# Channel-major input and output, two states in one scan, and the FFN block added into the output by DMA

**Profiler page.** How to read it: one execution, slowest core, us unless ns; L and a number is a source line. 1 busy time by engine, 2 the same in 40 slices (tenths; PEclk the granted TensorE clock), 3 DMA queues, 4 the chain that set the end, 5 groups by cost and what they waited for, 6 DMA issues and landing times.

```text
span 4323.4 us, 76248 instructions; the slowest of 8 cores (4303.6 to 4323.4 us)
## 1 busy us (share of the span) xinstructions
PE 4012.2 (93%) x20224; PEld 1954.6 (45%) x20224; DVE 3886.7 (90%) x3369; ACT 2616.6 (61%) x4677; POOL 3798.1 (88%) x3054
## 2 busy tenths in 40 slices
PE   3788877699999999999999999999999999999999
PEld 2333433344544445444544445444454445544444
DVE  3898887699999999999999899899999999999997
ACT  4998876666547664466546665476654765445542
POOL 2888787699989998999989999899989999899997
PEclk9999998899999999999999999999999999999999
DMA  6998999977887778877798678887788777886776
GB/s 204 291 282 260 307 292 302 264 179 177 228 223 198 185 180 235 231 184 188 192 245 212 169 193 215 225 200 180 186 230 225 189 182 191 224 204 149 173 186 170
DMA packets 620396, 924.42 MB, mean 214 GB/s; under 512 B 109216, under 2 KB 371648, under 8 KB 615360
## 3 DMA queue, kind: packets, MB, share of 16 engines
q1 hardware_dynamic: 553872, 681.97, 51.6%
q0 software_dynamic: 64512, 234.91, 29.4%
q10 hardware_dynamic: 1584, 2.65, 0.2%
HBM read 566.78 MB, written 117.70 MB: 158 GB/s over the span
## 4 chain that ended last, share of the span: by engine, by line
PE 33%; DVE 22%; issue 16%; DMA 11%; POOL 10%; ACT 4%; SPq 2%; DVEq 1%; ACTq 0%; POOLq 0%
PE ps_f L443 29%; DVE ps_h L679 18%; POOL Bu L785 7%; DMA acc<-w_t 7%; ACT wr L584 2%; PE ps_z L413 2%; DMA ld<-w 2%; DVE w_t L700 1%; POOL acc L808 1%; ACT ps_h L618 1%; PE ps_m L394 1%; SPq L831 1%; DMA wr<-scr_w 1%; POOL acc L800 1%; DMA idf<-identf 1%
## 5 line engine op out<-in xcount | busy, mean ns | idle before, releaser
L785 POOL TENSOR_TENSOR Bu<-u,bct 128x512 f32<-128x512 f32 x2048 | 2396.6, 1211 | 221.5 <-DVE ps_h L679 181.7
L679 DVE TENSOR_TENSOR_SCAN ps_h<-ps_h,st,Bu 128x512 f32<-128x512 f32 x1536 | 1903.6, 1276 | 98.0 <-POOL Bu L785 52.6
L443 PE MATMUL ps_f<-hid,wr 128*128 128x512 bf16 x8192 | 1862.1, 385 | 133.7 <-ACT wr L584 107.2
L443 PE MATMUL ps_f<-xn,wr 128*128 128x512 bf16 x8192 | 1848.8, 383 | 117.4 <-ACT wr L584 79.2
L618 ACT ACTIVATE ps_h<-delta,negA 128x512 f32<-128x512 f32 x2048 | 1331.4, 682 | 504.1 <-DVE w_t L700 309.2
L443 PEld LDWEIGHTS ps_f<-hid,wr 128*128 128x128 fp8e4 x8192 | 804.9, 99 | 1095.7 <-issue 212.6
L443 PEld LDWEIGHTS ps_f<-xn,wr 128*128 128x128 fp8e4 x8192 | 792.1, 98 | 1113.6 <-issue 230.7
L700 DVE TENSOR_TENSOR w_t<-ps_h,bct 128x1024 f32<-128x1024 f32 x768 | 940.6, 1225 | 96.9 <-DMA acc<-w_t 16.0
L802 POOL TENSOR_TENSOR acc<-acc,w_t 128x1024 f32<-128x1024 f32 x288 | 677.6, 2353 | 23.7 <-DMA acc<-w_t 18.3
L679 DVE TENSOR_TENSOR_SCAN ps_h<-ps_h,Bu 128x512 f32<-128x512 f32 x512 | 601.7, 1215 | 56.6 <-POOL Bu L785 38.2
L602 ACT COPY st<-ps_h 128x2 f32<-128x2 f32 x768 | 119.3, 155 | 824.1 <-DVE w_t L700 537.6
(11 more groups left out here) (66 smaller groups left out, 1358.2 us busy)
## 6 DMA issues: line engine op xcount, KB each, us to landing
acc<-w_t POOLq DMA_DIRECT2D x448, 512.0 KB, 6.7
wr<-scr_w SPq DMA_DIRECT2D x896, 256.0 KB, 4.1
ld<-w SPq DMA_DIRECT2D x129, 512.0 KB, 8.4
ld<-x SPq DMA_DIRECT2D x98, 512.0 KB, 4.8
hid<-w SPq DMA_DIRECT2D x64, 512.0 KB, 8.0
scr_w<-wr SPq DMA_DIRECT2D x128, 256.0 KB, 9.3
xz<-x SPq DMA_DIRECT2D x128, 256.0 KB, 6.8
scr_z<-xz SPq DMA_DIRECT2D x128, 256.0 KB, 5.5
```

Of the source, the lines that this page charges most:

```text
L443: ins = pe.matmul(ps_f[:, b * 512:(b + 1) * 512], wslot(m)[:, i * 128:(i + 1) * 128], rhs, start=(i == 0 and (j < NJ or q == 0)), stop=(i ...
L679: dve.tensor_tensor_scan(bank, bank, Bu[:, b * TT:(b + 1) * TT], first, ALU.mult, ALU.add).then_inc(s_scan, 1)
L785: pool.tensor_tensor(Bu[:, b * TT:(b + 1) * TT], u_t[:, :], bct[:, n * TT:(n + 1) * TT], ALU.mult).then_inc(s_Bu, 1)
```

**Old kernel.**

- time, median of three runs: 4326.89 us (4318.3 to 4939.2)
- the profiled execution: its time, its span: 4324.42 us, 4323.4 us
- spans of the eight cores: 4303.6 to 4323.4 us
- TensorE busy: 4012.2 us (93%)
- VectorE busy: 3886.7 us (90%)
- GpSimd busy: 3798.1 us (88%)
- ScalarE busy: 2616.6 us (61%)
- DMA queues, share of sixteen engines: hardware, software (adding DMAs): 51.6%, 29.4%
- DMA packets: all, under 2 KB: 620396, 371648

**Reference program.**

```python
# x: [16, 2048, 2048] fp32, N = 16 states, R = 128, hidden 8192
xn = layernorm(x)
# SSM block
xz = einsum('btd,rd->btr', xn, W_xproj)          # 128 + 16 + 16 rows
delta = softplus(einsum('btr,dr->btd', xz[..., :R], W_dt) + b_dt)
dA = exp(delta[..., None] * -exp(A_log))
Bu = delta[..., None] * B[:, :, None, :] * xn[..., None]
h_t = dA_t * h_(t-1) + Bu_t                      # over 2048 times, 16 states a channel
y_t = sum_n(h_t * C_t)
ssm = y + xn * D_param
# FFN block, weights by their sign
hidden = relu(einsum('bsd,hd->bsh', xn, sign(up_w)) * up_scale)
ffn = einsum('bsh,dh->bsd', hidden, sign(down_w)) * down_scale * output_scale
out = x + ssm + ffn
```

**Change tried.**

- x is also given channel-major (`xt`), and the output is channel-major and turned on the host. All fp32 transposes go, and the buffer that they used in PSUM becomes a third one for the FFN.
- One scan covers two states (1024 columns). dA is zero in the first column of each state, and ScalarE puts the first state of a stage, dA times the carried state plus Bu, into Bu there. Bu is made for two states by one instruction.
- The products go into groups of 2048 columns, in a ring of two. From the second stage on two groups are added by DMAs of 1 MB, and the third is halved by GpSimd and added by one of 512 KB.
- xn * D_param + x is one instruction of VectorE. GpSimd adds the two halves of y to it, and the block is stored into the output. ScalarE scales the FFN block, and a DMA adds it to the output in DRAM.

The diff is cut. A line of "..." stands for lines left out, among them the lines removed from the vector and GpSimd programs, which are in the code above.

```diff
-LA = 4
-LB = 4
+LB = 3
+NFB = 3
...
-    out_d = dram("out", [B_CORE * T, D], F32, "ExternalOutput")
+    cv_d = dram("cvals", [128, 5], F32, "ExternalInput")
+    xt_d = dram("xt", [D, B_CORE * T], F32, "ExternalInput")
+    out_d = dram("out", [D, B_CORE * T], F32, "ExternalOutput")
     scr_w = dram("scr_w", [UPT, 128, 2048], FP8, "Internal")
     scr_x = dram("scr_x", [NT, 4, 128, NDC * 128], BF16, "Internal")
     scr_bc = dram("scr_bc", [NT, 32 * TT], BF16, "Internal")
-    scr_z = dram("scr_z", [B_CORE * T, D], F32, "Internal")
...
-        w_t = sb("w_t", [128, 3 * 2 * TT], F32)
-        acc = sb("acc", [128, 2 * 4 * TT], F32)
-        Bu = sb("Bu", [128, LB * TT], F32)
+        w_t = sb("w_t", [128, 2 * 2048], F32)
+        acc = sb("acc", [128, 2 * 2048], F32)
+        Bu = sb("Bu", [128, LB * 1024], F32)
         delta = sb("delta", [128, 2 * TT], F32)
-        u_t = sb("u", [128, TT], F32)
+        u_t = sb("u", [128, 2 * TT], F32)
         xc = sb("xc", [128, 2 * TT], BF16)
         ld = sb("ld", [128, NLD * 1024], F32)
         xnt = sb("xnt", [128, 2 * 512], BF16)
-        dx = sb("dx", [128, TT], F32)
-        xz = sb("xz", [128, TT], F32)
+        xq = sb("xq", [128, 2 * TT], F32)
         zf = sb("zf", [128, 2 * TT], F32)
-        f_t = sb("f", [128, TT], F32)
+        dA0 = sb("dA0", [128, 2 * N], F32)
...
-        ps_h = pst("ps_h", [128, LA * 512], F32)
-        ps_f = pst("ps_f", [128, 2 * 512], F32)
+        ps_h = pst("ps_h", [128, 2 * 1024], F32)
+        ps_f = pst("ps_f", [128, NFB * 512], F32)
         ps_m = pst("ps_m", [128, 512], F32)
-        ps_z = pst("ps_z", [128, 512], F32)
...
+        def group_free(G):
+
+            s, i = divmod(G, 3)
             if s < NDC:
...
+                return (s_padd, 4 * s + 2 * i + 2) if i < 2 else (s_acc0, 2 * s + 1)
             return s_dadd[i], 16 * (s - NDC + 1)
...
-                s, o = divmod(h - 43, 32)
-                if o == 0 and 0 <= s < STEPS:
-                    if s < NDC:
-                        pe.wait_ge(s_acc0, s + 1)
-                    else:
-                        pe.wait_ge(s_halves, s - NDC + 1)
-                    pe.wait_ge(s_dx, s + 1)
-                    pe.wait_ge(*z_free)
-                    src = [dx[:, :]] + [aslot(s)[:, i * TT:(i + 1) * TT]
-                                        for i in range(4 if s < NDC else 2)]
-                    for i, a in enumerate(src):
-                        for b in range(4):
-                            ins = pe.matmul(ps_z[:, b * 128:(b + 1) * 128],
-                                            a[:, b * 128:(b + 1) * 128], idf[:, :],
-                                            start=(i == 0 and b == 0),
-                                            stop=(i == len(src) - 1),
-                                            is_transpose=True, skip_group_check=True)
-                    ins.then_inc(s_zT, 1)
-                    z_free = (s_zadd, s + 1)
...
-                for s in f_trans_at.get(h, ()):
-                    pe.wait_ge(s_f, s + 1)
-                    pe.wait_ge(*z_free)
-                    for b in range(4):
-                        ins = pe.matmul(ps_z[:, b * 128:(b + 1) * 128],
-                                        f_t[:, b * 128:(b + 1) * 128],
-                                        idf[:, :], start=True, stop=True, is_transpose=True)
-                    ins.then_inc(s_fT, 1)
-                    z_free = (s_oadd, s + 1)
...
+                        act.wait_ge(s_dA, 3 * PPS * (s - 1))
                     act.activation(dslot(s), ps_m[:, :], AF.Exp,
                                    bias=bdt_sb[:, c:c + 1]).then_inc(s_sp, 1)
                     act.wait_ge(s_sp, s + 1)
                     act.activation(dslot(s), dslot(s), AF.Ln, bias=1.0).then_inc(s_delta, 1)
+                    if s // NDC % SEQ:
+                        act.wait_ge(s_delta, s + 1)
+                        act.activation(dA0[:, (s % 2) * N:(s % 2 + 1) * N],
+                                       negA[:, c * N:(c + 1) * N], AF.Exp,
+                                       scale=dslot(s)[:, 0:1]).then_inc(s_dA0, 1)
...
-                    act.activation(dx[:, :], xslot(s), AF.Identity,
-                                   scale=dpar_sb[:, s % NDC:s % NDC + 1]).then_inc(s_dx, 1)
...
+                if o == 0 and 0 <= P < NP + 2:
                     if P >= 2:
                         act.wait_ge(s_w, P - 1)
-                        if carries((P - 2) // 128):
-                            act.wait_ge(s_st, carry_no(2 * (P - 2) + 1))
+                    if P >= 2 and carries((P - 2) // 128):
+                        col = 2 * (P - 2) % (NDC * N)
+                        act.copy(st[:, col:col + 2],
+                                 by_state(pair_bank(P - 2))[:, :, TT - 1]).then_inc(s_st, 1)
...
                     for e in range(2):
-                        a = (2 * P + e) % LA
-                        col = (s % NDC) * N + n + e
-                        act.activation(ps_h[:, a * 512:(a + 1) * 512], dslot(s), AF.Exp,
+                        col = 2 * P % (NDC * N) + e
+                        act.activation(pair_bank(P)[:, e * TT + 1:(e + 1) * TT],
+                                       dslot(s)[:, 1:TT], AF.Exp,
                                        scale=negA[:, col:col + 1]).then_inc(s_dA, 1)
+                    act.copy(by_state(pair_bank(P))[:, :, 0], cv_sb[:, 3:5]).then_inc(s_dA, 1)
+                    if s // NDC % SEQ:
+                        k, c = divmod(s, NDC)
+                        if j == 0:
+                            act.wait_ge(s_u, s + 1)
+                            act.wait_ge(s_cp, carried_steps(s))
+                        if c == 0 and j in (0, 4):
+                            act.wait_ge(s_bct[j // 2], 16 * (k + 1))
+                        for e in range(2):
+                            n = 2 * j + e
+                            o = P % LB * 1024 + e * TT
+                            act.activation(Bu[:, o:o + 1], bct[:, n * TT:n * TT + 1], AF.Identity,
+                                           scale=uslot(s)[:, 0:1],
+                                           bias=dA0[:, (s % 2) * N + n:(s % 2) * N + n + 1]
+                                           ).then_inc(s_put, 1)
...
-                        act.activation(f_t[:, :], ps_f[:, b * 512:(b + 1) * 512], AF.Identity,
-                                       scale=dsos[:, c:c + 1]).then_inc(s_f, 1)
+                        act.activation(zslot(s), ps_f[:, b * 512:(b + 1) * 512], AF.Identity,
+                                       scale=dsos[:, s % NDC:s % NDC + 1]).then_inc(s_f, 1)
...
-                g, o = divmod(h, 2)
-                if o == 0 and 0 <= g < NPOS:
-                    s, n = divmod(g, N)
+                P, o = divmod(h, 4)
+                if o == 0 and 0 <= P < NP:
+                    s, j = divmod(P, PPS)
                     k, c = divmod(s, NDC)
-                    dve.wait_ge(s_dA, g + 1)
-                    dve.wait_ge(s_Bu, g + 1)
-                    first = 0.0
+                    b = P % LB
+                    dve.wait_ge(s_dA, 3 * P + 3)
+                    dve.wait_ge(s_Bu, P + 1)
                     if k % SEQ:
...
+                        dve.wait_ge(s_put, N * (carried_steps(s) - 1) + 2 * j + 2)
+                    bank = pair_bank(P)
+                    dve.tensor_tensor_scan(bank, bank, Bu[:, b * 1024:(b + 1) * 1024], 0.0,
                                            ALU.mult, ALU.add).then_inc(s_scan, 1)
...
+                    if j < 2:
+                        to = aslot(s)[:, j * 1024:(j + 1) * 1024]
+                        if j == 0 and s >= 2:
+                            dve.wait_ge(s_y, s - 1)
+                    else:
+                        i = j // 2 - 1
+                        to = gslot(s, i)[:, j % 2 * 1024:(j % 2 + 1) * 1024]
+                        if j % 2 == 0 and 3 * s + i >= 2:
+                            dve.wait_ge(*group_free(3 * s + i - 2))
+                    if c == 0 and j in (0, 1, 4):
+                        if k == 0:
+                            dve.wait_ge(s_bct[{0: 1, 1: 3, 4: 5}[j]], 16)
+                        elif j != 1:
+                            dve.wait_ge(s_bct[{0: 1, 4: 3}[j]], 16 * (k + 1))
+                    dve.wait_ge(s_scan, P + 1)
+                    dve.tensor_tensor(to, bank, bct[:, (16 + 2 * j) * TT:(18 + 2 * j) * TT],
+                                      ALU.mult).then_inc(s_w, 1)
+
+                s, o = divmod(h - 26, 32)
+                if o == 0 and 0 <= s < STEPS:
+                    c = s % NDC
+                    dve.wait_ge(s_xc[s % 2], 16 * (s // 2 + 1))
+                    dve.wait_ge(s_xt[s % 2], 16 * (s // 2 + 1))
+                    dve.scalar_tensor_tensor(tslot(s), xslot(s), dpar_sb[:, c:c + 1], tslot(s),
+                                             ALU.mult, ALU.add).then_inc(s_t, 1)
+
+                s, o = divmod(h - 33, 32)
```

(185 more changed lines are left out.)

160 lines of the change are left out of this document (47 added, 113 removed).

**Forecast.** GpSimd, needing 475 us, was taken to bound a steady stage at 490 to 500 us. About 12 us less in each of seven stages and 20 in the first: 4326.9 less 105 gives about 4222 us, range 4110 to 4350.

**Outcome.** Slower: a run takes 4.2% more time than it did.

The changed kernel took 4511.16 us (median of ten runs), against 4359.7 us for the kernel before beside it. The ratio is 1.0416, with a 95% interval of 1.0393 to 1.0439: 4% slower. The comparison leaves disturbed executions out, in which the cores of one die run long, so it differs a little from the quotient of the medians. The profiled execution of the changed kernel has a span of 4515.2 us.

The account below looks back on a forecast made before the run.

Parts of the forecast that it names:

- VectorE's fused multiply-add: Steady stages, each step: one fused multiply-add, estimated at 0.7 to 1.2 us, replaces two 512-column adds of 0.68 us each.
- The scan: VectorE: two scans of 1.24 us become one of 2.3 us, saving about 0.15 us, 128 times a stage.
- TensorE lost its transposes: Steady stages: all fp32 transposes go, some 36 us a stage off 499 us busy, leaving about 463 us plus few waits.
- The first stage: First of the stages: 20 us less, as it drops 512-byte rows while its DMA is full.
- GpSimd, expected to need 475 us a stage and to set the step: Steady stages: GpSimd gains nothing and needs 475 us, so with some idle time a stage is 490 to 500 us.
- The wait for the 1 MB adding DMA: VectorE wants the buffer back after about 9.5 us; landing estimated at 9 to 10 us, costing 1 to 2 us in some steps.
- The way named as the strongest to a slower kernel: 1 MB adding DMA late every step, holding VectorE 3 us or more, 112 steps: about 4430 us; slower by over 2%: 0.13.
- The "tiny instructions" of ScalarE: ScalarE gets about 24 tiny instructions a step, but is busy only 287 us of 510; no cost was given.

**Why the prediction was wrong.**

The forecast was 4222 us, 2.4% faster, in a range of 4110 to 4350. It came out at 4511 us, 4.2% slower.

- **The step that failed: VectorE's fused multiply-add, put at 0.7 to 1.2 us.** It took 3.78 us on average. It was costed as work alone, for which the shortest run, 1.07 us, is an upper bound, and not as an instruction that must wait for GpSimd. It reads both xn and x from SBUF; the scans and products of the steady stages that it stands among, and both adds that it replaced, have one input in PSUM. This is the main cause. With that one instruction left out the kernel ran at 0.98 of the time before, instead of 1.04. With a plain add of the same two SBUF inputs it stayed at 1.04. With the same term read from PSUM the add took 0.68 us in every step, and the whole kernel, complete in its output, ran at 0.992 of the time before, 4279 to 4286 us.
- **The rule behind it.** The Trainium skill, SBUF — State Buffer, section "SBUF: two separate sides", says that VectorE and GpSimd share a port pair under an exclusive lock, which VectorE needs when two of its inputs lie in SBUF and GpSimd reads SBUF, and that the loser blocks fully. The traces agree: 123 of 128 multiply-adds end 0.54 to 0.57 us behind the end of a GpSimd instruction, and the adds that read the term from PSUM never wait, 0.676 to 0.680 us in 128 of 128. The page gives the pair to whichever engine starts first, for that instruction; here four or more GpSimd instructions ended before the multiply-add did in 41 steps, and for its length the trace decides.
- **The scan was right.** The forecast put one scan of two states at 2.3 us in place of two of 1.24 us; it takes 2.289 us. The scans together take 162 us less.
- **TensorE lost its transposes, but not as much time.** The forecast took 36 us off a stage of 499 us and left about 463. (36 us is what the profile adds up as the transposes' busy time; 260 of them at 273 ns each would be 71 us.) It was busy 480 to 481 us in steady windows of 530 us. The granted clock there was 0.95 to 0.97, where it had been 0.99, and a matmul of the FFN took 391 to 396 ns on average, where it had taken 383 to 385. TensorE also waited more for what other engines gave, 107.4 us for the relu outputs against 27.1.
- **The first stage was put at 20 us less and got 59 us longer.** The second stage's first scan starts at 718.5 us, where it had started at 659.5, and with the multiply-add left out it still starts at 691.0. The DMAs did get lighter, as forecast: packets under 2 KB fell from 371648 to 105520, and the DMA share of the first 700 us from 0.91 to 0.82. That gave no time. Two adds of VectorE there with two inputs in SBUF take 83 us, where one took 43; whether they are what lengthens it was not tested.
- **GpSimd, expected to need 475 us a stage and to set the step, did not.** It was busy 454 to 460 us of 530 in a steady window: a Bu product of two states takes 2.26 us, where two single ones took 2.42. It waited 654 us in all for VectorE's scans, against 182 before. That was VectorE's delay passed on: with the multiply-add left out it fell to 394 us.
- **The wait for the 1 MB adding DMA was put at 1 to 2 us in some steps, and that was about right:** 97.0 us in 56 waits, with a median landing of 8.2 us, where 9 to 10 were estimated. The way named as the strongest to a slower kernel was this DMA, at 3 us or more in each of 112 steps and 4430 us. (3 us in 112 steps are 336 us; 4430 us is 208 us over the forecast, which had 1 to 2 us of it in some steps already.) It does cost something: with both 1 MB additions left out the kernel is level with the kernel before (0.998). Part of that is the multiply-add itself getting shorter, from 3.78 to 2.97 us, as GpSimd has less lined up. But it is not what turned the sign: with the additions kept and the multiply-add left out, the kernel is 2% faster.
- **The "tiny instructions" of ScalarE were not costed.** Those that put the first state of a stage into Bu take 378 ns each, 508 us in all, and VectorE waited 63.5 us for them. Once the multiply-add is cured they are next in line: taking them out as well moved the kernel from 0.992 to 0.981.

With the one bad term left out, 4228 to 4232 us were measured, close to the 4222 forecast. That is partly luck. The stages from the second to the seventh took 15 us less than before, where 12 were forecast, and the first 31 us more, where 20 less were forecast. That kernel also spares the multiply-add's own work, some 0.7 us a step.

**What to carry to other kernels.**

When an add moves off PSUM to a version with both inputs in SBUF, look at what GpSimd does at that point: the price here was not the work but the queue in front of it. If GpSimd is nearly always busy, keep one input of each VectorE instruction in PSUM; ScalarE put it there for 0.67 us. Giving the add to another engine is a second way, which no run here tried. Compare the mean of an instruction with its shortest run in the trace: 3.8 us against 1.07, for one and the same shape, says wait, not work, even where the profile counts it as busy and shows no idle time before it.

**What the runs showed of the hardware.**

- A VectorE instruction that is held back is shown as busy, with no idle time before it. One multiply-add counts 5.07 us, of which the last 0.57 us lie behind the end of the GpSimd instruction before it. The longest was 9.59 us.
- VectorE does not always get in at the next boundary between two GpSimd instructions. In 41 of the 128 steps of the changed kernel four or more of them ended first, and in 39 of these it got in only when GpSimd itself had to wait for VectorE's scan. Of all 128 steps, GpSimd had to wait for VectorE in 64 when VectorE got in, and in 47 its next instruction was the issue of a DMA. But in 75 steps such an issue also ended inside the multiply-add with another GpSimd instruction behind it, so what decides was not settled.
- The same kind of instruction, added to the kernel before, waited at most steps for the rest of one product of 512 columns and took 1.05 us. In these two kernels its place against GpSimd's program made more of the time than its own work did.
- TensorE after a wait. One multiply-add of the changed kernel, from 2017.90 us, took 5.06 us. ScalarE then waited 4.21 us for VectorE's next product, its relu output came late, and TensorE's matmuls stood idle for 4.51 us. Behind that, weight loads of the FFN are 0.43 us apart and then 0.21 us. The granted clock was 0.50 to 0.51 from 2029.3 to 2032.6 us, the lower of its two levels, 1.2 GHz, and 1.00 from 2034 us on.

```profile
2029.26 0.14 PEld L430 LDWEIGHTS ps_f<-xn,wr 128*128 128x128 fp8e4 x2 [4.97 <-issue]
...
2032.23 0.15 PEld L430 LDWEIGHTS ps_f<-xn,wr 128*128 128x128 fp8e4 x1 [0.28 <-issue]
2032.65 4.89 PEld L430 LDWEIGHTS ps_f<-xn,wr 128*128 128x128 fp8e4 x23 [0.27 <-issue]
```
```profile
2029.30:2031.00 1.70, 1.70 (x5) 0.61 (x6) 1.70 (x2) 0.88 (x2) 1.70 (x2) 0.51 1.03 376
2031.00:2032.60 1.60, 1.60 (x5) 0.56 (x4) 1.50 (x2) 1.60 (x5) 1.03 (x2) 0.50 0.32 122
2034.00:2037.00 3.00, 3.00 (x15) 1.37 (x14) 2.90 (x2) 3.00 (x8) 2.40 (x3) 1.00 0.29 57
```

The second view is that of windows: after the busy times of the engines stands the granted clock. So this stall of VectorE cost TensorE twice, once as the wait and once as the slower matmuls behind it.
